# A pair loop written out on all five engines, and waits taken off VectorE, in an attention and feed-forward kernel

**Trace summary.** The page is one execution under the profiler, slowest core; times in us unless marked ns, Lnnn a source line. Parts: engine busy times, 40 slices in busy tenths (PEclk is TensorE's granted clock), DMA queues, the critical chain, the costliest instruction groups (busy, mean ns, idle before and its releaser), DMA issues.

```text
span 1140.2 us, 21889 instructions
## 1 busy us (share of the span) xinstructions
PE 1095.7 (96%) x6223; PEld 654.6 (57%) x6223; DVE 897.6 (79%) x1797; ACT 677.8 (59%) x1334; POOL 667.2 (59%) x682
## 2 busy tenths in 40 slices
PE   4989999999999999999999999999999999999998
PEld 2545556565555655555565555556565555556577
DVE  6887787877778787878778787877878778787873
ACT  5865566565565666556566655656565665565453
POOL 2267665657667565665756566576656667664300
PEclk9999999999999999999999999999999999999999
DMA  5453656554454555455455545535564553545501
GB/s 157 88 98 77 126 106 128 102 115 91 91 121 101 120 113 113 81 116 109 87 120 113 122 81 113 115 75 120 115 129 85 117 106 67 123 98 111 95 1 74
DMA packets 367516, 117.40 MB, mean 103 GB/s; under 512 B 313088, under 2 KB 361344, under 8 KB 367488
## 3 DMA queue, kind: packets, MB, share of 16 engines
q1 hardware_dynamic: 367488, 117.05, 49.4%
HBM read 39.39 MB, written 2.12 MB: 36 GB/s over the span
## 4 chain that ended last, share of the span: by engine, by line
PE 68%; DVE 13%; issue 9%; ACT 6%; POOL 3%; DVEq 1%; DMA 0%; ACTq 0%; POOLq 0%; SPq 0%
PE psC L1113 40%; PE psS L1113 14%; PE psC L1236 14%; DVE p L980 3%; DVE attn L963 2%; ACT attn L733 2%; DVE qk L912 2%; POOL wqk L492 2%; ACT raw L679 2%; POOL wqk L489 1%; DVE res L996 1%; DVE psS L973 1%; ACT psS L711 1%; DVE bound L935 1%; DVE negmax L973 0%
## 5 line engine op out<-in xcount | busy, mean ns | idle before, releaser
L1113 PE MATMUL psC<-xb,wqk 128*128 128x512 f16 x1356 | 328.1, 381 | 11.0 <-POOL wqk L492 9.4
L711 ACT ACTIVATE psS<-psS,negmax 128x128 f32<-128x128 f32 (+7 forms) x256 | 182.8, 714 | 229.2 <-DVE negmax L973 226.7
L1113 PE MATMUL psC<-wos,attn 128*128 128x512 f32 x768 | 254.4, 442 | 14.1 <-DVE attn L963 9.0
L973 DVE CUSTOM_DVE_ANT_0 psS<-psS,mask,undo_qk 128x128 f32<-128x128 f32 (+7 forms) x256 | 209.0, 822 | 67.1 <-PE psS L1113 46.0
L980 DVE SCALAR_TENSOR_TENSOR p<-psS,p 128x128 f16<-128x128 f32 (+7 forms) x256 | 192.7, 753 | 59.5 <-ACT p L719 56.3
L1113 PE MATMUL psS<-qkT 128*128 128x512 f16 (+3 forms) x1152 | 230.0, 327 | 1.3 <-DVE p L980 0.9
L1113 PEld LDWEIGHTS psC<-xb,wqk 128*128 128x128 f16 x1356 | 124.3, 98 | 159.0 <-issue 21.8
L996 DVE SCALAR_TENSOR_TENSOR res<-psC,rinv,res 128x512 f32<-128x512 f32 x256 | 190.2, 743 | 10.9 <-DVE rinv L987 7.0
L1236 PE MATMUL psC<-pT,v 128*128 128x512 f16 (+3 forms) x1152 | 197.6, 326 | 0.0
L1113 PE MATMUL psC<-wvs,xb 128*128 128x256 f16 x1536 | 188.6, 273 | 0.4 <-POOL wvs L492 0.4
L489 POOL TENSOR_TENSOR wqk<-raw,one 128x512 f16<-128x512 f32 x122 | 115.8, 949 | 117.0 <-ACT raw L679 104.4
(11 more groups left out here) (89 smaller groups left out, 934.9 us busy)
## 6 DMA issues: line engine op xcount, KB each, us to landing
raw<-in_L_attn_wkv SPq DMA_DIRECT2D x64, 256.0 KB, 3.3
raw<-in_L_attn_wq SPq DMA_DIRECT2D x32, 256.0 KB, 3.5
raw<-in_L_attn_wo SPq DMA_DIRECT2D x32, 256.0 KB, 3.2
pT<-p SPq DMA_TRANSPOSE x256, 4.3
wrow<-wmax_rows SPq DMA_DIRECT2D x45, 64.0 KB, 4.7
res<-in_L_attn_hidden_states SPq DMA_DIRECT2D x8, 256.0 KB, 5.8
out<-res SPq DMA_DIRECT2D x8, 256.0 KB, 2.0
raw<-in_L_ffn_k SPq DMA_DIRECT2D x3, 256.0 KB, 3.6
```

The costliest lines, as they stand in the source:

```text
L711: nc.scalar.activation(row, row, ACT.Exp, bias=negmax[:, n:n + 1], scale=-1.0, accum_out=rowsum[:, j % 2, n:n + 1]) \
L973: nc.vector.tensor_tensor_reduce(row, row, mask[:, S - width:S], undo_qk[:, j % 2:j % 2 + 1], 3e38, ALU.add, ALU.min, negmax[:, n:n + 1]). ...
L1113: last = nc.tensor.matmul(out_ap, w, x, start=k == 0, stop=k == len(terms) - 1)
```

**Starting point.**

- median of 3 runs: 1142.3 us (1141.19 to 1142.65)
- the profiled execution: its time, its span: 1142.3 us, 1140.2 us
- instructions in the span: 21889
- PE (matmul) busy: 1095.7 us, 96%
- VectorE (DVE) busy: 897.6 us, 79%
- ScalarE (ACT) busy: 677.8 us, 59%
- GpSimd (POOL) busy: 667.2 us, 59%
- granted TensorE clock: 0.999 of full speed
- instruction queues, DMA: 14 fetches, 0.23 MB, and 14 fetches, 0.11 MB
- the chain that ended last: PE 68%, DVE 13%, issue 9%, ACT 6%, POOL 3%, DVEq 1%

**Reference program.**

```python
x = hidden                                    # (1, 1024, 512), float32
n = layernorm(x)
q = (n @ wq)  per head: 32 heads, 192 wide, of which 128 are used
k, v = n @ wkv  per head, 128 wide each
p = softmax(causal(q @ k.T * 192 ** -0.5))    # per head, 1024 x 1024
x = x + concat(p @ v) @ wo                    # (4096, 512)
h = relu(s0 * layernorm(x) @ W0) * 2          # W = +1 or -1 from the booleans k0, k1, k2
h = relu(s1 * [h[:410], -4 * h[410:]] @ W1) * 2
x = x + s2 * [h[:410], -4 * h[410:]] @ W2
```

**Change tried.** The loop of `groups` becomes a Python loop, so that all 17 turns are written out and every wait's value is a constant. On VectorE several waits go: those of `gather` on `x1_kept` for product 3 (it stays for 2), on `qk_hi_done`, and of product 7 on `gathered[5]`; that of `maxima` on `bounded[0]` for rows 1 to 7 of a head; and `maxima` no longer adds to `max_go`, which nothing waits for.

```diff
         def groups(eng, body):
 
-            body(-1)
-            body(0)
-            body(1)
-            with eng.Fori(2, NG - 1) as g:
+            for g in range(-1, NG):
                 body(g)
-            body(NG - 1)
...
             def gather(g, j, n, bank):
 
                 wait(dve, done["x"], g, 7, j, n - 14)
-                if n < 4:
+                if n == 2:
                     wait(dve, x1_kept, g, 1, j, -1)
                 reused = {2: Q0, 3: Q1, 4: K0, 5: K1}.get(n)
                 if reused is not None:
-                    wait(dve, qk_hi_done[reused], g, 1, j, 0)
+
                     wait(dve, qk_lo_done[reused], g, 1, j, 0)
-                for earlier in {4: (3,), 5: (4,), 6: (5,), 7: (5,)}.get(n, ()):
+                for earlier in {4: (3,), 5: (4,), 6: (5,)}.get(n, ()):
                     wait(dve, gathered[earlier], g, 1, j, -1)
...
                 row = psS[:, n % 2, 0:width]
-                wait(dve, bounded[0], g, 5, j, 5)
+                if n == 0:
+                    wait(dve, bounded[0], g, 5, j, 5)
                 wait(dve, done["s"], g, 8, j, n + 1)
-                dve.sem_inc(max_go, 1)
                 nc.vector.tensor_tensor_reduce(row, row, mask[:, S - width:S], undo_qk[:, j % 2:j % 2 + 1], 3e38, ALU.add, ALU.min,
                                                negmax[:, n:n + 1]).then_inc(max_done, 1)
```

More of the change, by code:

```diff
@@ L315, in build @@
         turn_go = sem("turn_go")
-        max_go = sem("max_go")
         max_done = sem("max_done")
```

**Outcome.** The kernel needs nearly the same time, 0.34% less.

The changed kernel took 1137.3 us (median of 5 runs, 1137.21 to 1139.17) beside 1142.5 us before (5 runs, 1141.19 to 1143.19). The ratio is 0.9966, with a 95% interval of 0.9955 to 0.9977: faster by a third of a per cent. Later, beside eleven rounds of the parts of the change, six runs of the same kernel gave 0.9970 (0.9958 to 0.9982).

The account below looks back on a forecast made before the run. The prediction took TensorE to bound the turns. It subtracted 1.0 us for written-out turns and 1.2 us for the thinner VectorE stream from 1142.3 us, giving 1140.1 us, and forecast 1140.3 us, range 1136.8 to 1143.5 us.

Parts of the forecast that it names:

- the prediction's sum: Whole kernel: 1142.3 us less 1.0 us and 1.2 us gives 1140.1 us; the likeliest time was put at 1140.3 us.
- TensorE bounds the turns: Loop turns: matmuls busy 64.70 of 65.87 us, so shorter waits can give back only the remaining 1.17 us a turn.
- three stalls: TensorE's waits in a turn: 0.57 us for GpSimd's split weights, 0.27 us for VectorE's low part, 0.19 us for a gathered product.
- The written-out turn in the trace before: Turns 2 to 14: written out, a turn takes 65.79 us against 65.87 us; thirteen at 0.08 us give 1.0 us.
- VectorE is busy 52.6 of 65.87 us, so it has slack: VectorE in a turn: it has slack; register work reaches the chain of waits in pieces of 0.02 to 0.05 us.
- The thinner VectorE stream: VectorE, fewer waits and semaphore additions: another 0.08 us a turn over 15 turns, some 1.2 us, an estimate.
- Late instruction fetches: Thirteen turns: fetches stall TensorE some 0.4 us each, ending at about 1145.5 us; chance of slower by over 0.2%: 0.13.

**Why the prediction was right in its direction and range, and too small in its main term.**

Main cause: in the loop, VectorE's waits needed register arithmetic on VectorE's own sequencer, 40 ns an operation, and at a place where VectorE had no long instruction in front under which to do it, the next instruction started late. That VectorE's loop had to go is shown by the times. With VectorE alone written out, every wait kept, the kernel took 1140.2 us beside 1142.4 us (ratio 0.9984, 0.9975 to 0.9993); with the four other engines written out and VectorE left in the loop it took 1142.2 us (0.9999, 0.999 to 1.0008). All five written out with all waits kept made 1140.1 us (0.9978), and the waits and the increment taken off VectorE on top brought it to 1138.1 us in the later runs (0.9970). That it is the arithmetic is seen at one such place (0.32 us from start to start in the loop, 0.21 us written out) and borne out by the kernel with the loop kept and some two dozen waits fewer, which was 0.07 us a turn shorter; how many such places a turn has was not counted. VectorE's own branch at the end of the loop is not the cause: with VectorE written out TensorE is 0.09 us ahead just before it and 0.09 us ahead just behind it.

The result was 5.2 us faster in the first five runs and 4.3 us in six later ones, where the prediction's sum was 2.2 us and its forecast 2.0 us. So 1137.3 us lies only 0.5 us inside the lower end of the range: the range was wide enough and the direction right, but the sum was about half of the gain, and that the time still fell inside is in part luck. A turn is called undisturbed below when it is less than 0.1 us longer than its neighbours.

- **TensorE bounds the turns, 64.70 of 65.87 us, so at most the 1.17 us a turn in which it waits can be given back, from three stalls.** TensorE did bound the turns, but the gain didn't come out of that time. A turn became 0.22 us shorter, PE's busy time fell by 0.30 us with the same matmuls, and its idle time rose from 1.17 to 1.25 us. Of the three stalls of 0.57, 0.19 and 0.27 us one was gone and the two others were 0.69 and 0.36 us. The time given back lay in small holes under the overlapping records of matmuls, which this step had left out. As far as this step goes, that a gain came all the same was luck.
- **The written-out turn in the trace before lasts 65.79 us against 65.87; thirteen turns at 0.08 us are 1.0 us.** The way was right, the term too small. With the loop alone gone an undisturbed turn was 65.69 us, 0.19 us shorter, and the median was 2.3 us lower. The number had stood in the trace: product 1 of turn 1 starts at 126.03 us and product 1 of turn 2 at 191.73 us, 65.70 us. I had cut the stretch where GpSimd starts the second half of its split of the weights, at 124.72 and 190.51 us. The first of these lies in written-out code, the second in the loop, and there the hand-over from ScalarE through GpSimd takes longer: from the start of ScalarE's scaling to that mark 2.34 us (122.38 to 124.72) in the one and 2.43 us (188.08 to 190.51) in the other. Those 0.09 us were added to the written-out turn.
- **VectorE is busy 52.6 of 65.87 us, so it has slack, and its register work reaches the chain of waits in pieces of 0.02 to 0.05 us.** The slack is true of the turn, wrong of the place that counts. There the start of the next instruction came 0.11 us later in the loop than written out, a loss that no row of the chain lists as a piece.
- **The thinner VectorE stream brings another 0.08 us a turn, 1.2 us.** It was a guess, and no clean number stands in its place. By the medians the waits and the increment taken off on top of the loop brought 2.0 us together and nothing when only one of them was taken off. By undisturbed turns they brought 0.04 us together (65.69 to 65.65 us), some 0.5 us in all; the rest lies in late turns, of which the changed kernel had none in two traces, and in what executions differ by. In the loop the covered waits alone are worth 0.07 us a turn (1141.3 us, ratio 0.9987), written out nothing that shows in a turn (65.69 and 65.70 us). So the two halves of the change overlap: both remove the same arithmetic.
- **Late instruction fetches may stall TensorE 0.4 us in each of thirteen turns.** Late turns exist, and of that size, but they are rare: of 12 turns, three were late by 0.2 to 0.4 us in one execution of the kernel with the loop gone and all waits kept, one of them by a late data transfer, and none in the two traces of the changed kernel. That fetches caused the others was argued, not shown. The 0.4 us stood on no row of the trace, and the 1145.5 us that it led to lay outside the stated range.

The four other engines have a share as well. With them alone written out TensorE no longer waited 0.19 us for a gathered product, but waited 0.24 us for VectorE earlier in the turn, and the turn stayed at 65.87 us. With VectorE alone written out undisturbed turns were 65.77 us in the mean, with all five 65.69 us. So about 0.11 of the 0.19 us came with VectorE alone, and the rest needed both, by one trace of each.

The Trainium skill says in Advanced Engine Details and Errata, section Sequencer Loop, that a control instruction executes in the sequencer's microcode, while engine instructions are pushed into a queue of their own. If so, arithmetic is hidden while the instruction ahead is long enough. The trace agrees: behind an instruction of 0.69 us the next started 0.61 us later with the arithmetic and 0.60 us without, but behind one of 0.29 us it was 0.32 us with two operations of 40 ns and 0.21 us without. In Runtime: NRT & Kernel Launch, section Instruction fetch mechanics, the Trainium skill says that a taken branch out of the window held on chip forces a fetch before execution goes on, and that this is one reason to unroll. The runs here don't show that as the reason: between 300 and 960 us the loop kernel fetched no instructions at all, and with the four engines other than VectorE written out the time stayed the same (1142.2 us).

**What to carry to other kernels.**

When a loop's waits are computed in registers, look for the places where a chain passes from a short instruction to the next on one engine, and compare start to start with a written-out copy of the same code; neither the busy share nor the bracket shows a lost overlap. Begin with the engine on which those places lie: here VectorE, and the other four brought nothing without it. Then look what the engine that sets the pace waits for next: a wait that goes can be paid back at another one. And compare stretches only between starts of the same instruction in the same kind of code, best on the engine that sets the pace: 0.09 us at a boundary was half of the effect looked for.

**What the runs showed of the hardware that was not expected.**

**Data transfers took longer in the kernels that fetch more code.** The transfers of the middle of the trace, 300 to 960 us, in the kernel before and in the changed one (packets, MB, share of the time of 16 engines):

```profile
q1 hardware_dynamic: 228064, 70.30, 50.9%
```

```profile
q1 hardware_dynamic: 228385, 70.37, 55.4%
q8 instruction: 30, 0.49, 0.3%
q14 instruction: 28, 0.23, 0.3%
```

The same data took 9% more of the engines' time, while the fetches themselves took 0.6%. Over all nine traces that share goes with the number of fetches in the stretch: 50.9% without any, 51.3% with 1 (loop kept, covered waits gone), 51.5% with 12 (VectorE alone written out), 53.6% with 47 (the four others written out) and 54.6 to 55.9% with 58 to 60 (all five written out). That the fetches are the cause isn't shown: in all kernels of 53.6% and more the engine that issues the transfers is written out too. The longest transpose hardly changed: of the 64 whose landing every trace records, it took 6.4 us in the kernel before and 6.7 us in the changed one. Over all recorded landings it would be 6.4 and 10.1 us, but those are 64 transposes before and 192 after, so the two don't compare.

**A late turn with its cause in view.** In the kernel with the loop alone gone, the chain of waits in one late turn goes through the row of maxima that is read back from memory:

```profile
664.34 7.24 DMA wrow<-wmax_rows
671.57 0.02 issue
671.60 0.30 DVE bound L931
```

That transfer takes 5.0 us in the median of this kernel. Here the chain gives it 7.24 us, VectorE stood for 1.93 us, and the turn was 0.4 us longer. The one late turn of the changed kernel with the increment put back (0.3 us longer) has the same sign: VectorE stood 1.85 us for this transfer, and TensorE then 0.54 us for VectorE. Another late turn of the kernel with the loop alone gone has another sign, in VectorE's timeline:

```profile
197.26 0.29 DVE L976 SCALAR_TENSOR_TENSOR p<-psS,p 128x128 f16<-128x128 f32 x1 [0.89 <-ACT p L715]
...
197.79 0.69 DVE L908 SCALAR_TENSOR_TENSOR qk<-psC,x 128x512 f32<-128x512 f32 x1 [0.24 <-issue]
```

VectorE stands 0.24 us without any wait, at the same instruction of turn 2 in all three kernels that had VectorE written out with its covered waits kept (at 197.8, 195.8 and 197.0 us), and not in the other six. A stall tied to a place in the code speaks for code arriving late, and in the kernel shown one instruction fetch falls between 196 and 200 us; but in the kernel with VectorE alone written out none falls between 195.5 and 197.1 us, just ahead of the same stall. So it stays an argument. By Instruction fetch mechanics in Runtime: NRT & Kernel Launch of the Trainium skill, a sequencer fetches its next block while it executes the current one, and the cost is mostly hidden; "mostly" would agree with the 0.2 to 0.4 us of a few turns here, if these stalls are fetches.
